# 64-expert layer: results put back by accumulating indirect DMAs, pair by pair, in place of a one-hot product

**Profile.** The page is one execution under the profiler, slowest core; times in us unless marked ns, Lnnn a source line. Parts: engine busy times, 40 slices in busy tenths (PEclk is TensorE's granted clock), DMA queues, the critical chain, the costliest instruction groups (busy, mean ns, idle before and its releaser), DMA issues.

```text
span 2904.5 us, 57252 instructions
## 1 busy us (share of the span) xinstructions
PE 2552.1 (88%) x23322; PEld 1635.9 (56%) x23322; DVE 1778.1 (61%) x3078; ACT 1158.8 (40%) x1939; POOL 834.3 (29%) x909
## 2 busy tenths in 40 slices
PE   6868389797988799999999997999996998978896
PEld 3546348565555466666666665445544555646674
DVE  3767434476454699899899994455553124657424
ACT  4446120253531566666666664011112112556310
POOL 1344200111010366666576562000000000213214
PEclk9979579998998999999999998999997999989898
DMA  2010560100002333333333333000000001000242
GB/s 86 2 36 2 157 162 1 24 17 13 17 18 76 106 105 106 102 110 109 96 111 108 110 89 119 6 1 3 1 1 0 19 0 41 19 23 3 70 146 80
DMA packets 103081, 166.57 MB, mean 57 GB/s; under 512 B 23138, under 2 KB 56644, under 8 KB 101572
## 3 DMA queue, kind: packets, MB, share of 16 engines
q1 hardware_dynamic: 100516, 156.08, 18.3%
q0 software_dynamic: 2304, 6.82, 0.8%
HBM read 144.63 MB, written 11.53 MB: 54 GB/s over the span
## 4 chain that ended last, share of the span: by engine, by line
PE 71%; DVE 10%; issue 4%; ACT 3%; DMA 2%; POOL 2%; SPq 1%; DVEq 0%; POOLq 0%; ACTq 0%
PE banks L2438 8%; PE banks L2398 7%; PE banks L2393 7%; PE banks L2819 5%; PE banks L1701 4%; PE banks L3223 4%; PE banks L2833 3%; PE banks L1945 3%; PE banks L2427 2%; PE banks L2885 2%; PE banks L3570 2%; PE banks L2413 2%; PE banks L3233 2%; PE banks L3534 2%; PE banks L3554 2%
## 5 line engine op out<-in xcount | busy, mean ns | idle before, releaser
L2532 DVE SCALAR_TENSOR_TENSOR work<-banks,weights,work 128x496 f32<-128x496 f32 (+2 forms) x408 | 297.7, 732 | 67.0 <-ACT work L2491 48.2
L2438 PE MATMUL banks<-work 128*128 128x256 f32 x1024 | 248.6, 386 | 1.0 <-DVE work L2621 1.0
L2398 PE MATMUL banks<-work,weights 128*128 128x512 f32 x512 | 242.2, 596 | 3.3 <-ACT work L2496 3.3
L2393 PE MATMUL banks<-work,weights 128*128 128x512 f32 x512 | 242.6, 596 | 0.1
L2675 POOL TENSOR_TENSOR work<-work 128x512 f32<-128x512 f32 x128 | 184.0, 1437 | 138.0 <-PE banks L2427 136.9
L2686 POOL TENSOR_TENSOR work<-work 128x512 f32<-128x512 f32 x124 | 170.3, 1373 | 117.0 <-ACT work L2511 116.8
L2438 PEld LDWEIGHTS banks<-work 128*128 128x128 f32 x1024 | 184.3, 190 | 26.0 <-issue 1.0
L3019 DVE TENSOR_TENSOR work<-banks,weights 128x1024 f32<-128x1024 f32 x96 | 116.6, 1221 | 124.1 <-PE banks L2819 124.1
L2398 PEld LDWEIGHTS banks<-work,weights 128*128 128x128 f32 x512 | 97.8, 191 | 127.1 <-issue 122.9
L2658 POOL TENSOR_TENSOR work<-work 128x512 f32<-128x512 f32 x128 | 144.7, 1131 | 56.8 <-DMA work<-decay_rows 56.7
L2491 ACT ACTIVATE work<-banks,weights 128x512 f32<-128x512 f32 x128 | 98.8, 772 | 134.0 <-PE banks L2393 133.9
(11 more groups left out here) (446 smaller groups left out, 5352.3 us busy)
## 6 DMA issues: line engine op xcount, KB each, us to landing
weights<-in_mamba_in SPq DMA_DIRECT2D x128, 258.5 KB, 3.2
work<-decay_rows SPq DMA_DIRECT2D x256, 128.0 KB, 3.0
weights<-in_mamba_out SPq DMA_DIRECT2D x128, 129.0 KB, 2.1
work<-in_moe_w1v SPq DMA_DIRECT2D x12, 768.0 KB, 13.9
weights<-in_moe_w SPq DMA_DIRECT2D x16, 352.0 KB, 3.5
work<-in_moe_w SPq DMA_DIRECT2D x12, 384.0 KB, 15.2
work<-work SPq DMA_DIRECT2D x16, 272.0 KB, 4.0
work<-work SPq DMA_DIRECT2D x32, 68.0 KB, 2.1
```

The costliest lines, as they stand in the source:

```text
L2393: ins = pe.matmul(X, ring[:, 0, k, :], m.xsT[:, k, g, :], start=(k == 0), stop=(k == 1))
L2398: ins = pe.matmul(G, ring[:, 1, k, :], m.xsT[:, k, g, :], start=(k == 0), stop=(k == 1))
L2438: ins = pe.matmul(m.flat(6 + t // 2)[:, (t % 2) * D:(t % 2 + 1) * D], of_tile(m.h4[:, n % 4, :], t), m.wos[:, n % 2, :], start=(c == 0 and ...
L2532: ins = dve.scalar_tensor_tensor(y3[:, :, shift:S], x3[:, :, 0:S - shift], tap[:, 3 - shift:4 - shift], y3[:, :, shift:S], ALU.mult, ALU.add)
```

**Starting point.**

| What | Value |
|---|---|
| median of 3 runs | 2907.35 us |
| profiled execution, its own time | 2906.39 us |
| span of its trace | 2904.5 us |
| this layer, first matmul to last written tile | 306.32 to 534.56 us |
| PE busy, share of span | 2552.1 us, 88% |
| DVE busy | 1778.1 us, 61% |
| ACT busy | 1158.8 us, 40% |
| POOL busy | 834.3 us, 29% |
| hardware DMA queue q1, share of 16 engines | 18.3% |
| software DMA queue q0 | 0.8% |

**Reference program.**

```python
logits = x @ router_w.T
wts, idx = top_k(softmax(logits), 8)
wts = wts / sum(wts)
# expert e: slots 0..31 hold its first 32 tokens, in token order
h = silu(einsum('ecd,efd->ecf', xg, w1)) * einsum('ecd,efd->ecf', xg, v1)
y = einsum('ecf,efd->ecd', h, w2)
yr = y[e_s, pos_c] * where(valid, w_s, 0.0)[:, None]
out = zeros((T, D)).at[tok_s].add(yr)
x = layernorm(x + out)
```

**Modification.** The one-hot matrices and the product with them are gone. For each pair of slot tiles, VectorE builds a 256 x 256 matrix that is 1 where two slots hold the same token, and TensorE multiplies it with the pair's weighted results, so that each copy of a token holds the pair's sum for it. The first copy gets the token's row as its index, all other slots a dummy row. GpSimd adds the two tiles of a pair to a DRAM buffer by indirect accumulating DMAs, and waits for those of the pair before. The buffer is zeroed during the layer before. When all pairs are in, the buffer is read back in four groups, and the residual and norm run from there. In the routing, the maxima run over 1024 values on 128 partitions, and a small merge of the two halves follows; the weights' reciprocal moves ahead of the last maximum. One more quad of expert weights is loaded during the layer before.

```diff
     for q in range(8, NS):
         sp.wait_ge(*L.after("slot_y_ready", q - RING2 + 1))
         load(q)
+    sp.wait_ge(*L.after("slot_y_ready", NS))
+    for c in range(1):
+        sp.wait_ge(*L.after("summed0", 16 * NS))
+        for g in range(GROUPS):
+            for h in range(2):
+                sp.dma_start(m.back[64 * h:64 * h + 64, c, 4 * g:4 * g + 4, :], sums[c][h][:, 4 * g:4 * g + 4, :])\
+                  .then_inc(L.s("back_quad%d" % g), 16)
...
+        half = slice(E2 * (g // 2), E2 * (g // 2 + 1))
...
-            ins = pe.transpose(m.flat(6 + g % 2)[0:E2, q * P:(q + 1) * P], m.val[:, 4 * g + q, :], m.ident[:])
+            ins = pe.matmul(m.flat(6 + g % 2)[half, q * P:(q + 1) * P], m.val[:, 4 * g + q, :], m.ident[:], start=True, stop=True)
         ins.then_inc(L.s("valT_ready"), 1)
...
+    pe.wait_ge(*L.after("halves_found", 1))
+    pe.wait_ge(*L.after("xsT_kept", GROUPS))
+    for half in range(2):
+        ins = pe.matmul(m.flat(0)[0:E2, half * C2:(half + 1) * C2], m.ident[:, half * E2:(half + 1) * E2], m.halves, start=True, stop=True)
+    ins.then_inc(L.s("halves_moved"), 1)
     pe.wait_ge(*L.after("found", 1))
     pe.wait_ge(*L.after("logits_kept", GROUPS))
     for e in range(4):
         ins = pe.matmul(m.flat(4)[e * C2:(e + 1) * C2, 0:NS], m.vs, w["l2_pick"][:, e * NS:(e + 1) * NS], start=True, stop=True)
...
-    pe.wait_ge(*L.after("slots_known", 1))
...
+    pe.wait_ge(*L.after("ids_known", 1))
+    for q in range(NS):
+        ins = pe.matmul(m.flat(q // 4)[:, (q % 4) * P:(q % 4 + 1) * P], m.idxf[:, q:q + 1].to_broadcast([P, P]), m.ident[:], start=True, stop=True)
+        if q % 4 == 3:
+            ins.then_inc(L.s("ids_in_rows"), 1)
+    pe.wait_ge(*L.after("valT_kept", GROUPS))
+    for k in range(PAIRS2):
+        pe.wait_ge(*L.after("same_ready", k + 1))
+        for b in range(2):
+            for a in range(2):
+                ins = pe.matmul(m.flat(7)[:, (2 * k + b) * 8:(2 * k + b + 1) * 8], m.same[:, k, a, b * P:(b + 1) * P], w["l2_before"][:, a, :],
+                                start=(a == 0), stop=(a == 1))
+    ins.then_inc(L.s("earlier_ready"), 1)
...
+        q = i - 4
+        if 0 <= q < NS and q % 2:
+            k = q // 2
+            pe.wait_ge(*L.after("slot_y_kept", q + 1))
+            if k >= 1:
+                pe.wait_ge(*L.after("z_kept", k))
+            for b in range(2):
+                for a in range(2):
+                    ins = pe.matmul(m.flat(5)[:, b * D:(b + 1) * D], m.same[:, k, a, b * P:(b + 1) * P], m.yw[:, k % 2, a, :],
+                                    start=(a == 0), stop=(a == 1))
+            ins.then_inc(L.s("z_ready"), 1)
...
+            if q == 1:
+                pe.wait_ge(*L.after("rows_known", 1))
...
-    pe.wait_ge(*L.after("slot_y_kept", NS))
-    for T in range(NT):
-        g = T // 4
-        pe.wait_ge(*L.after("back_matrix", T + 1))
-        if T % 4 == 0 and g >= 2:
-            pe.wait_ge(*L.after("r_kept", 4 * g - 4))
-        for q in range(NS):
-            ins = pe.matmul(m.flat(T % 8)[:, 0:D], m.big[:, T % 2, q * P:(q + 1) * P], m.yw[:, q, :], start=(q == 0), stop=(q == NS - 1))
-        ins.then_inc(L.s("y_ready"), 1)
...
+        half = slice(E2 * (g // 2), E2 * (g // 2 + 1))
...
-        act.copy(m.valT[:, 512 * g:512 * (g + 1)], m.flat(6 + g % 2)[0:E2, :]).then_inc(L.s("valT_kept"), 1)
+        act.copy(m.valT[half, 512 * (g % 2):512 * (g % 2 + 1)], m.flat(6 + g % 2)[half, :]).then_inc(L.s("valT_kept"), 1)
...
+        q = i - 4
+        if 0 <= q < NS and q % 2:
+            k = q // 2
+            act.wait_ge(*L.after("z_ready", k + 1))
+            if k >= 4:
+                act.wait_ge(*L.after(l2_chain(k), 32 * l2_turn(k - 4) + 32))
+            act.copy(m.z[:, k % 4].rearrange("p b d -> p (b d)"), m.flat(5)).then_inc(L.s("z_kept"), 1)
...
-        then(dve.max(m.vs[:, 8 * r:8 * r + 8], m.valT))
+        ins = dve.max(m.halves[:, 8 * r:8 * r + 8], m.valT)
...
-            then(dve.match_replace(out=m.valT, in_to_replace=m.vs[:, 8 * r:8 * r + 8], in_values=m.valT, imm_value=-1.0))
-    dve.memset(m.pause[:, :], 0.0).then_inc(L.s("found"), 1)
-    dve.wait_ge(*L.after("masked", 1))
-    then(dve.tensor_reduce(m.rsum, m.wt, AX.X, ALU.add))
-    dve.reciprocal(m.rrec, m.rsum).then_inc(L.s("rec_ready"), 1)
+            then(ins)
+            then(dve.match_replace(out=m.valT, in_to_replace=m.halves[:, 8 * r:8 * r + 8], in_values=m.valT, imm_value=-1.0))
+        else:
+            ins.then_inc(L.s("halves_found"), 1)
+        if r == C2 // 8 - 2:
+            dve.wait_ge(*L.after("masked", 1))
+            then(dve.tensor_reduce(m.rsum, m.wt, AX.X, ALU.add))
+            dve.reciprocal(m.rrec, m.rsum).then_inc(L.s("rec_ready"), 1)
+    dve.wait_ge(*L.after("halves_moved", 1))
+    for r in range(C2 // 8):
+        from_ = m.flat(0)[0:E2, 0:2 * C2] if r == 0 else m.merged
+        ins = dve.max(m.vs[:, 8 * r:8 * r + 8], from_)
+        if r < C2 // 8 - 1:
+            then(ins)
+            then(dve.match_replace(out=m.merged, in_to_replace=m.vs[:, 8 * r:8 * r + 8], in_values=from_, imm_value=-1.0))
+        else:
+            ins.then_inc(L.s("found"), 1)
...
+    dve.tensor_scalar(m.idxf, spread, -1.0, 2.0 * TOK, ALU.mult, ALU.add).then_inc(L.s("ids_known"), 1)
+    dve.wait_ge(*L.after("ids_known", 1))
+    dve.tensor_scalar(m.tid.bitcast(mybir.dt.uint32), m.idxf, TOK - 1.0, None, ALU.min).then_inc(L.s("slots_known"), 1)
...
+    then(dve.tensor_tensor(m.off, m.idxf, w["l2_dummy"], ALU.subtract))
+    for k in range(PAIRS2):
+        dve.wait_ge(*L.after("ids_in_rows", k // 2 + 1))
+        dve.tensor_tensor(m.same[:, k], m.flat(k // 2)[:, (k % 2) * 2 * P:(k % 2 + 1) * 2 * P].unsqueeze(1).to_broadcast([P, 2, 2 * P]),
+                          m.idxf[:, 2 * k:2 * k + 2].unsqueeze(2).to_broadcast([P, 2, 2 * P]), ALU.is_equal).then_inc(L.s("same_ready"), 1)
+    dve.wait_ge(*L.after("earlier_ready", 1))
+    then(dve.tensor_tensor(m.cnt8.rearrange("p (k b) n -> p k (b n)", b=2), m.flat(7)[:, 0:NS * 8].rearrange("p (k c) -> p k c", k=PAIRS2),
+                           w["l2_mine"].unsqueeze(1).to_broadcast([P, PAIRS2, 16]), ALU.mult))
+    then(dve.tensor_reduce(m.cnt, m.cnt8, AX.X, ALU.add))
+    then(dve.scalar_tensor_tensor(m.cnt, m.cnt, 0.0, m.valid, ALU.is_equal, ALU.mult))
+    then(dve.tensor_tensor(m.cnt, m.cnt, m.off, ALU.mult))
+    dve.tensor_tensor(m.row.bitcast(mybir.dt.uint32), m.cnt, w["l2_dummy"], ALU.add).then_inc(L.s("rows_known"), 1)
...
-    def one_hot(T):
-        dve.tensor_tensor(m.big[:, T % 2, :].rearrange("p (s t) -> p s t", t=P),
-                          m.tidT[:, T, :].unsqueeze(2).to_broadcast([P, NS, P]),
-                          w["l2_order"].unsqueeze(1).to_broadcast([P, NS, P]), ALU.is_equal).then_inc(L.s("back_matrix"), 1)
...
-    dve.wait_ge(*L.after("slot_y_ready", NS))
-    one_hot(0)
-    one_hot(1)
...
+    for g in range(GROUPS):
+        quad = slice(4 * g, 4 * g + 4)
+        dve.wait_ge(*L.after("back_quad%d" % g, 32))
+        dve.tensor_tensor(m.back[:, 0, quad, :], m.back[:, 0, quad, :], m.x[:, quad, :], ALU.add).then_inc(L.s("r_kept"), 1)
+        dve.wait_ge(*L.after("r_kept", g + 1))
+        for t in range(4):
...
+        if g >= 1:
             normalise(g - 1)
...
+    pool.wait_ge(*L.after("rows_known", 1))
+    for k in range(PAIRS2):
+        pool.wait_ge(*L.after("z_kept", k + 1))
+        if l2_turn(k) >= 1:
+            pool.wait_ge(*L.after(l2_chain(k), 32 * l2_turn(k)))
+        for b in range(2):
+            q = 2 * k + b
+            pool.indirect_dma_start(m.scratch["moe_sum0"], bass.IndirectOffsetOnAxis(ap=m.row[:, q:q + 1].bitcast(u32), axis=0),
+                                    m.z[:, k % 4, b, :], None, compute_op=ALU.add).then_inc(L.s(l2_chain(k)), 16)
...
+def l2_chain(k):
+    return "summed0"
+
+
+def l2_turn(k):
+    return k
...
+SCRATCH = {"moe_rows": (TOK, ROW2), "moe_sum0": (TOK + 2 * P, D), "decay_rows": (GROUPS * CT * 2, 8 * S), "slot_x": (2 * TOK, D), "slot_y": (TOK, D)}
...
+            if layer == 2:
+                for q in BEFORE2[2:]:
+                    up, down = l2_quad(m, q)
+                    m.early += [(up, dram["moe_w1v1"][q]), (down, dram["moe_w2"][q])]
+                m.early += [(scratch["moe_sum%d" % c], dram["moe_zeros"]) for c in range(NCHAIN2)]
...
-    c["l2_order"] = np.broadcast_to(order[None, :], (P, P))
-    c["l2_tile_start"] = np.broadcast_to(2 * np.arange(NT)[None, :], (P, NT))
...
+    c["l2_before"] = blocks < np.arange(8)[None, None, :]
+    c["l2_mine"] = (blocks == np.arange(8)[None, None, :]).reshape(P, 16)
+    c["l2_dummy"] = TOK + d[:, None] + P * (np.arange(NS) % 2)[None, :]
+    c["moe_zeros"] = np.zeros((TOK + 2 * P, D))
```

(137 more changed lines are left out.)

**Predicted.** Bound by routing, then data, then TensorE's 112.53 us product. Turns ending near 430, read back 4, groups 18, last write 2 give about 454; with 5 lost, near 462, 72 us earlier than 534.56: 2835 us, range 2812 to 2868.

**After the run.** Run time went down by 2.8%.

The changed kernel takes 2831.95 us (median of 4 runs, 2819.66 to 2833.25), against 2908.68 us for the kernel before in 4 runs (2907.16 to 2910.64). The ratio is 0.9724, with a 95% interval of 0.9703 to 0.9746: faster by 2.8%, about 77 us. The profiled execution took 2833.25 us, and its span is 2831.4 us.

The account below looks back on a forecast made before the run.

Parts of the forecast that it names:

- The product is gone and nothing of equal length takes its place.: TensorE's 112.53 us product back to token rows goes; eight accumulating turns, a read back and a VectorE tail replace it.
- The shorter routing starts the gathers 9 us earlier.: In the routing, seven passes at 2.29 us each take about half, less a small merge; gathers start near 341 us.
- The products that count earlier copies delay the slots a little, and the first pair is ready near 364 us.: Ahead of the slots, 32 products that count earlier copies delay them a little; first pair ready near 364 us.
- Four turns of 10 us beside the weight loads, four of 6.5 us after them, to end near 430 us.: Putting back: a turn is two GpSimd issues (0.96 us each, 0.3 between) and a landing; eight turns end near 430.
- The weight quads still set the pace of the slots, and the last comes near 400 us.: In the slot products, expert weight loads remain the limit; the last quad lands near 400 us, against 408.89 before.
- The read back takes 4 us, the tail 20.: After the turns: read back about 4 us, four groups about 18, power and last write 2; ends about 454.
- 5 us go to a lower TensorE clock after the lull, and to longer landings.: An allowance of 5 us for a lower TensorE clock and longer landings puts the layer's end near 462 us.
- The strongest way to a slower kernel: Accumulating landings of 17 us or more: turns of 20 us, layer end 548, kernel 2921 us; slower has chance 0.05.

**Why the prediction was right.**

The main cause: before, an unbroken one-hot product of 112.53 us stood between the last slot result and the last norm. The change replaces it by eight accumulating turns in series (a turn adds one pair of slot tiles to the buffer in DRAM by two DMAs, once those of the pair before have landed). They begin while the slots still run and take 65.2 us in all (365.54 to 430.71 of the trace after). What followed the last slot product up to the end of the putting back fell from 115.45 to 30.00 us, and the kernel from 2908.68 to 2831.95 us. That the product paced its stretch is shown by leaving out half of it in the kernel before: the stretch fell to 58.84 us and the kernel to 2855.52 us, 59.6 less than the 2915.09 us of the kernel before beside it. That the series of turns sets the end now is shown by letting each pair wait only for the pair two before it, with odd pairs in a second buffer: the layer became 15.39 us shorter, and the kernel took 2814.73 us.

The prediction of 2835 us (2812 to 2868) held. It was made on the clock of the trace before, in which the layer starts at 306.32 us; in the trace after it starts at 302.54. Counted from the layer's start:

| Step | forecast, us | measured, us |
|---|---|---|
| start to the first pair | 57.7 | 61.6 |
| eight turns, from there to the last landing | 66 | 66.6 |
| read back, norms, last write | 24 | 23.2 |
| lower TensorE clock, longer landings | 8 | none seen beside the rows above |
| the layer | 155.7 | 151.3 |

The sum as forecast has a slip: 454 us and the 5 us that it names for the clock and the landings are 459, and it goes on with 462. The layer came out 4.3 us shorter than forecast and the other layers 3.8 us longer than before, and the changed kernel's runs spread over 13.6 us (2819.66 to 2833.25). The mechanism was right; that the time came within 3 us is in part luck. The steps, one by one:

- *The product is gone and nothing of equal length takes its place.* Right, with the numbers above.
- *The shorter routing starts the gathers 9 us earlier.* Right for the gathers: the first was issued 44.6 us after the layer's start before (350.87 less 306.32), 35.7 after (338.19 less 302.54). The slots themselves began 6.05 us earlier, because the 11.21 us of small products that count earlier copies ended last, and no longer the gathers. With the old scan (2048 values on 64 partitions, no merge) put back alone the layer took 9.34 us more, so most of the 77 us lie elsewhere.
- *The products that count earlier copies delay the slots a little, and the first pair is ready near 364 us.* Right in kind: ScalarE's copy of it began at 364.16. The exact hit is luck, since the layer had started 3.8 us earlier; from its start the first pair came 3.9 us later than forecast.
- *Four turns of 10 us beside the weight loads, four of 6.5 us after them, to end near 430 us.* The end was 430.71, but by two errors that cancel: two turns beside the loads, not four, at 13.45 and 13.03 us, and six after them at 5.7 to 7.3, 6.45 in the mean. Even the 6.5 hides errors: the estimate took 0.96 us for an issue, which took 1.56, and nothing for the 0.7 us from a landing to the next issue, and it counted the second issue apart from the landing, which includes it. With the loads of the last eight weight quads left out the first two took 6.46 and 6.54 us. The estimate had taken the landing beside the loads from a gather, 7.1 us; an accumulate there took 10.8 and 10.5. With plain indirect writes in the series, the same wait was 7.5 us, and a turn after the loads 4.42.
- *The weight quads still set the pace of the slots, and the last comes near 400 us.* Wrong, at no cost here. TensorE waited 2.4 us for the first expert weights in all, and its last products with them began at 395.39. The slots took 48.43 us in place of 52.11, with 15.3 us of the pairs' products among them, at a granted clock of 0.96 in place of 0.70. One more quad of weights is also loaded ahead of the layer; no run takes the clock and this quad apart. What set the end was the series: with odd pairs in a second buffer, which is not read back, the layer was 15.39 us shorter, and the chain went through the slots again.
- *The read back takes 4 us, the tail 20.* Right: 5.0 (430.71 to 435.72) and 18.2 (to 453.88). This is a cost of the change: before, the norms of all but the last group ran beside the product, and only 4.89 us were left behind it.
- *5 us go to a lower TensorE clock after the lull, and to longer landings.* The clock fell, but no loss shows. In the lull from 405 to 453.88 us, in which TensorE waited for the sums and did nothing, the granted clock was 0.53, near the lower of its two levels (1.2 GHz). The eight products at the start of the next layer took 6.63 us after it and 6.64 us before the change, where TensorE had been busy at 0.97 until 8 us earlier. From the first of them to the first of the products below, further on in the kernel, 375.3 us passed both in the trace before (537.7 to 913.0) and in the trace after (457.0 to 832.3):

```profile
L2329 PE MATMUL banks<-ident,x x32: 273/421/478, 913.0 to 919.4; 128*128 128x128 f32 x32
```

```profile
L2401 PE MATMUL banks<-ident,x x32: 272/421/475, 832.3 to 838.7; 128*128 128x128 f32 x32
```

  So the 7.6 us that the trace after took longer behind this layer came later; what caused them is open. The longer landings are in the turns above.

The strongest way to a slower kernel was a turn of 20 us, which needed an accumulate to land in 17 us or more. Alone it lands in 3.8 us, and in 10.8 beside the weight loads.

The Trainium skill, page "DMA: Bandwidth & Descriptors", section "Anatomy of one DMA — SWDGE (gpsimd) path", gives a fit of 2.0 us plus the bytes at 436 GB/s for a DMA issued from GpSimd: an estimate by it is 2.3 us for 128 KB. The trace agrees for plain indirect writes (2.40 us, from the start of the issue); an accumulating one took 3.8. The section "SWDGE vs HWDGE vs iDMA" of this page says that each DMA engine takes the queues of GpSimd and of SyncE in turn. The run without the loads of the last eight weight quads agrees with it as far as it goes: the landing of the first turn fell from 10.77 to 3.79 us.

**What to carry to other kernels.**

A one-hot product that puts rows back takes every slot tile times every token tile, though each slot holds one token; when it alone sets the end of a stage, accumulating indirect DMAs can do the work while the stage still runs, even in series. Size such a series by the turn (two issues, a landing, a hand-over), once with the engines free and once beside the loads that run at that time, and ask which of the two the first turns meet. Count the tail as well: what ran beside the long product comes back behind the series.

**What the runs showed of the hardware.**

- An accumulating indirect DMA of 128 rows of 1 KB held GpSimd 1.56 us in its issue and landed in 3.8 us; a plain one took 0.97 and 2.40. Beside the loads of the expert weights the landings were 10.8 and 7.5 us.
- Maxima on VectorE over 128 x 1024 values (partitions x values) took 1.21 us, over 64 x 2048 2.29 us, and the replacements 1.21 and 2.27: as many values, spread over twice the partitions, took about half the time.
- With up to two pairs of accumulates in flight, the products with the last weight quad that TensorE waited for began 93.0 us after the layer's start, against 89.6 with one, in one execution of each. That the accumulates held the loads back is not shown.
- After 17.55 us of small products TensorE ran the slots at a granted clock of 0.96; before the change, after 20.0 us without work, at 0.70. The same products took 331 and 420 ns.
